# Routing moved into the first head, experts spread over all heads, and the low halves of the norm summed on GpSimd

### What is the reference?

```python
# attention: 8 key/value heads, 2 query heads each, 128 wide
qk = q @ k.T / sqrt(128); a = qk**2 * exp(logG[t] - logG[s])   # causal
logG = cumsum(log_sigmoid(6.906768 + xn @ Wg))
norm = a.sum(-1) + 1e-6
y = (a @ v) / norm; s = y @ Wc + bc
# experts: 32 routed (top 6, out of the best 4 of 8 groups) and 2 shared, each 256 -> 128 -> 256
s = sigmoid(xn @ Wr.T + br); group_w = top2(s by group).sum()
w = s[picked] / (s[picked].sum() + 1e-20) * 2.5
h = relu(xn @ W1.T)**2 @ W2.T; acc += gate[:, e] * h
```

### What does the change do?

The table of experts by head is new: two in head 0, four in head 1, five each in heads 2 to 5, four in head 6, three in head 7, and one in the tail. The router's score is taken in the opening, its picking and weights in head 0, and the gates are stored at the end of head 0. Two of the four value products of the second half move into the opening. GpSimd adds the low halves of a over the key chunks (384, 256 and 128 columns wide), and the norm reads the first 128 columns of a_lo and the sum, instead of all four chunks of a_lo. The weighing runs ahead of the norm. In the opening the tokens are loaded in four parts, the decay sums are built up in PSUM, ScalarE instead of GpSimd writes xn, twelve more idle matmuls stand behind the token turns, and the decay is released and masked chunk by chunk.

```diff
--- before.py
+++ after.py
@@ -37,17 +37,16 @@
 SLOTS = 5
 
 
+FILLED = ("  x x", " xxxx", "xxxxx", "xxxxx", "xxxxx", "xxxxx", "xxxx ", "xxx  ")
+
+
 def fills(h):
 
-    if h == 1:
-        return [0, None, None, 1, None]
-    if h == 2:
-        return [None, None, 2, 3, 4]
-    return [5 + (h - 3) * SLOTS + s for s in range(SLOTS)] if 3 <= h < HKV else [None] * SLOTS
-
-
-LAST_IN = fills(HKV - 1)[-1]
-TAIL = range(LAST_IN + 1, N0)
+    done = sum(there.count("x") for there in FILLED[:h])
+    return [done + FILLED[h][:s].count("x") if FILLED[h][s] == "x" else None for s in range(SLOTS)]
+
+
...
+WARM_UP, WARM_TURN, WARM_NORM = 10, 6, 14
 AHEAD_W = 3
 
 COL_AT = {"bu": 0, "bv": 2, "bg1": 4, "bg2": 5, "conv0": 7, "conv1": 9, "conv2": 11, "conv_b": 13, "bc": 15}
...
@@ -444,12 +448,12 @@
                 load_ahead(step + 2)
                 if h + 1 < HKV:
                     load_wc(h + 1)
-                if h == 1:
-                    store_gates(ex0, E0, 1)
-                    load_gates(ex0, 0)
                 load_ahead(step + 3)
                 load_next_gates(ex0, f[3])
                 load_ahead(step + 4)
+                if h == 0:
+                    store_gates(ex0, E0, 1)
+                    load_gates(ex0, 0)
                 load_next_gates(ex0, f[4])
                 load_ahead(step + 5)
             for n, e in enumerate(TAIL):
...
@@ -482,6 +486,8 @@
                     for k in range(KC):
                         mm = pe.transpose(turned(n)[:, k, at:at + P], norm_tok[:, t, k * P:(k + 1) * P], ident[:, :])
                     mm.then_inc(tok_turned, 1)
+                    if t % 2:
+                        keep_warm(WARM_TURN)
 
             def layernorm():
@@ -541,8 +547,8 @@
                     pe.wait_ge(qk_ready, 3 * h + turn)
                 else:
                     after(pe, out_added, KC * (h - 1))
-                    if h == 2:
-                        pe.wait_ge(rt_copied, 1)
+                if h == 1 and turn == 2:
+                    pe.wait_ge(rt_copied, 1)
                 for k in range(KC):
                     at = (k * (REP + 1) + n) * DH
                     mm = product3(pe, proj_bank(h, turn), w(w_hi, "qk", h, at), w(w_lo, "qk", h, at),
@@ -573,14 +579,14 @@
 
                 i = h * REP + q
                 if i == 0:
-                    pe.wait_ge(decay_raw, 1)
+                    pe.wait_ge(decay_raw, TT)
                 after(pe, fixed, 3 * (i - 1) + 2)
-                pe.wait_ge(a_ready, h * NSCORE + (NSCORE if q else 4))
                 for j, (_, width) in enumerate(CHUNKS):
                     at = A_AT[j, q]
                     pe.matmul(norm_ps[:, T - width:T], ones_r[:, :], a_hi[:, at:at + width], start=(j == 0), stop=False)
-                    mm = pe.matmul(norm_ps[:, T - width:T], ones_r[:, :], a_lo[:, at:at + width], start=False, stop=(j == TT - 1))
-                mm.then_inc(summed, 1)
+                pe.matmul(norm_ps[:, 0:P], ones_r[:, :], a_lo[:, A_AT[0, q]:A_AT[0, q] + P], start=False, stop=False)
+                pe.wait_ge(lo_summed, LO_ADDS * (i + 1))
+                pe.matmul(norm_ps[:, P:T], ones_r[:, :], lo_sum[:, q], start=False, stop=True).then_inc(summed, 1)
 
             def weigh(h, q):
 
@@ -590,6 +596,7 @@
                 if q == 0 and h == HKV // 2:
                     pe.wait_ge(v_ready, 2 * TT)
                 after(pe, y_ready, i)
+                pe.wait_ge(a_ready, h * NSCORE + (NSCORE if q else 4))
                 head = slice(h * DH, (h + 1) * DH)
                 for j, (_, width) in enumerate(CHUNKS):
                     at = A_AT[j, q]
@@ -614,14 +621,17 @@
 
             def decay_sums():
                 pe.wait_ge(logg_ready, 1)
-                pe.matmul(one_ps[:, 0, 0:small], upto[:, :], logg[:, :], start=True, stop=True).then_inc(sums_ready, 1)
-                pe.matmul(one_ps[:, 1, 0:small], ones[:, :], logg[:, :], start=True, stop=True).then_inc(sums_ready, 1)
+                pe.matmul(one_ps[:, 0, 0:small], upto[:, :], logg, start=True, stop=False)
+                for j in range(1, TT):
+                    mm = pe.matmul(one_ps[:, 0, j * HKV:small], ones[:, :], logg[:, 0:small - j * HKV], start=False, stop=(j == TT - 1))
+                mm.then_inc(sums_ready, 1)
 
             def turn_g():
 
+                pe.wait_ge(g_ready, 1)
+                pe.matmul(norm_ps, ones[:, :], g_diag, start=True, stop=True).then_inc(g_spread, 1)
                 pe.wait_ge(g_ready, 3)
-                pe.transpose(y_ps[:, 0:P], g[:, :], ident[:, :]).then_inc(g_turned, 1)
-                pe.matmul(norm_ps, ones[:, :], g_diag, start=True, stop=True).then_inc(g_spread, 1)
+                pe.transpose(y_ps[:, 0:P], g, ident[:, :]).then_inc(g_turned, 1)
 
             def turn_gates(stage, weight, bank):
                 pe.wait_ge(rt_gates, stage + 1)
@@ -740,46 +750,45 @@
             project(0, 0)
             project(0, 1)
             values(0, [2])
-            decay_sums()
             project(0, 2)
             values(0, [3])
+            decay_sums()
+            values(1, [0])
             turn_g()
+            values(1, [1])
             for h in range(HKV):
                 f, last = fills(h), h == HKV - 1
                 scores(h, 0)
                 scores(h, 1)
                 if h == 0:
-                    values(1, [0])
+                    values(1, [2])
                 fill(f[0])
                 scores(h, 2)
                 scores(h, 3)
                 if h == 0:
-                    values(1, [1])
+                    values(1, [3])
                 fill(f[1])
                 scores(h, 4)
-                norm(h, 0)
                 weigh(h, 0)
                 scores(h, 5)
+                norm(h, 0)
                 if h:
                     output(h - 1, 0)
-                else:
-                    values(1, [2])
                 fill(f[2])
                 if h:
                     output(h - 1, 1)
-                if h == 1:
-                    pe.wait_ge(out_added, KC)
-                    turn_gates(0, weight0, proj_ps)
                 if not last:
                     project(h + 1, 0)
-                if h == 0:
-                    values(1, [3])
                 fill(f[3])
                 if not last:
                     project(h + 1, 1)
...
@@ -948,14 +959,18 @@
             act.wait_ge(absz_ready, 1)
             act.activation(u[:, :], absz[:, :], ACT.Exp, scale=-1.0).then_inc(u_ready, 1)
             v_high(0, [1])
+            act.wait_ge(rt_logit, 1)
+            act.activation(score[:, :, :], weight0[:, :, :], ACT.Exp, scale=-1.0).then_inc(rt_score_ready, 1)
             split_hi(4)
             qk_high(0, 0)
-            split_hi(5)
             qk_high(0, 1)
             v_high(0, [2])
+            split_hi(5)
             qk_high(0, 2)
             v_high(0, [3])
+            v_high(1, [0])
             decays(0)
+            v_high(1, [1])
             for h in range(HKV):
                 f, last, step = fills(h), h == HKV - 1, h * (SLOTS + 1)
                 if h:
@@ -965,38 +980,32 @@
                 square(h, 1)
                 split_ahead(step)
                 if h == 0:
-                    v_high(1, [0])
-                    act.wait_ge(rt_logit, 1)
-                    act.activation(score[:, :, :], weight0[:, :, :], ACT.Exp, scale=-1.0).then_inc(rt_score_ready, 1)
-                if h == 1:
-                    act.wait_ge(rt_scaled, 1)
-                    act.activation(masked[:, :, 0:E0], score[:, :, :], ACT.Ln).then_inc(rt_ln, 1)
-                    act.wait_ge(rt_ln, 1)
-                    act.activation(masked[:, :, 0:E0], masked[:, :, 0:E0], ACT.Exp, scale=-0.5).then_inc(rt_root, 1)
+                    v_high(1, [2])
                 square_first(f[0])
                 square(h, 2)
                 square(h, 3)
                 split_ahead(step + 1)
                 if h == 0:
-                    v_high(1, [1])
+                    v_high(1, [3])
                 square_first(f[1])
                 square(h, 4)
+                square(h, 5)
                 log_norm(h, 0)
                 invert(h, 0)
-                square(h, 5)
                 y_high(h, 0)
                 if not last:
                     decays(h + 1)
                 split_wc(h)
                 split_ahead(step + 2)
+                square_first(f[2])
                 if h == 0:
-                    v_high(1, [2])
-                square_first(f[2])
+                    act.wait_ge(rt_scaled, 1)
+                    act.activation(masked[:, :, 0:E0], score[:, :, :], ACT.Ln).then_inc(rt_ln, 1)
+                    act.wait_ge(rt_ln, 1)
+                    act.activation(masked[:, :, 0:E0], masked[:, :, 0:E0], ACT.Exp, scale=-0.5).then_inc(rt_root, 1)
                 split_ahead(step + 3)
                 if not last:
                     qk_high(h + 1, 0)
-                if h == 0:
-                    v_high(1, [3])
                 square_first(f[3])
```

(166 more changed lines are left out.)

23 lines of the change are left out of this document (12 added, 11 removed).

### What did one profiled run look like?

One profiled execution on the slowest core, in us unless ns is written; L12 is line 12 of the kernel. 1 busy time (PEld: TensorE's weight loads), 2 busy tenths in 40 slices (PEclk: granted clock), 3 DMA queues, 4 the chain that ended last, 5 costly groups with the idle time before them and its releaser, 6 DMA issues.

```text
span 450.3 us, 5046 instructions; the slowest of 8 cores (442.9 to 450.3 us)
## 1 busy us (share of the span) xinstructions
PE 384.0 (85%) x1707; PEld 308.6 (69%) x1707; DVE 274.2 (61%) x490; ACT 237.5 (53%) x431; POOL 138.3 (31%) x133
## 2 busy tenths in 40 slices
PE   4976748568597997998998898899989999999994
PEld 4754636346476885885786786777867868888883
DVE  5674565653654765765766667577547696744434
ACT  3525252543445657567576486575645854454432
POOL 3602130131005124224224224222420236645451
PEclk9866877677879999999999999999999999999998
DMA  5403120002202322421421540432330217463401
GB/s 159 128 1 131 35 71 0 23 27 79 89 1 82 116 95 96 138 106 54 145 94 25 174 141 14 151 95 69 120 105 0 71 38 234 142 204 125 161 1 47
DMA packets 17498, 40.38 MB, mean 90 GB/s; under 512 B 2528, under 2 KB 3264, under 8 KB 17472
## 3 DMA queue, kind: packets, MB, share of 16 engines
q1 hardware_dynamic: 17472, 40.05, 27.8%
HBM read 39.40 MB, written 0.64 MB: 89 GB/s over the span
## 4 chain that ended last, share of the span: by engine, by line
PE 72%; DVE 16%; ACT 8%; issue 3%; DMA 1%; POOL 0%; SPq 0%; DVEq 0%
PE ring_ps L120 15%; PE ring_ps L122 13%; PE ring_ps L121 13%; PE acc_ps L120 6%; PE acc_ps L121 5%; PE acc_ps L122 5%; PE one_ps L582 3%; PE one_ps L581 2%; PE one_ps L120 2%; PE one_ps L121 2%; PE one_ps L122 2%; DVE qk_lo L1245 1%; DVE xn L1289 1%; ACT qk_hi L862 1%; DMA scratch<-in_x_tok 1%
## 5 line engine op out<-in xcount | busy, mean ns | idle before, releaser
L1510 POOL TENSOR_TENSOR w_lo<-w_raw,w_hi 128x512 fp32r<-128x512 f32 (+1 forms) x59 | 89.5, 1521 | 154.4 <-ACT w_hi L802 154.4
L120 PE MATMUL ring_ps<-xn_hi,w_hi 128*128 128x512 f32 (+1 forms) x208 | 84.9, 408 | 19.8 <-DVE qk_lo L1245 14.9
L122 PE MATMUL ring_ps<-xn_hi,w_lo 128*128 128x512 f32 (+1 forms) x208 | 82.7, 398 | 0.0
L121 PE MATMUL ring_ps<-xn_lo,w_hi 128*128 128x512 f32 (+1 forms) x208 | 82.6, 397 | 0.0
L120 PEld LDWEIGHTS ring_ps<-xn_hi,w_hi 128*128 128x128 f32 x208 | 40.3, 194 | 33.1 <-DVE qk_lo L1245 18.8
L867 ACT ACTIVATE a_hi<-ring_ps 128x512 fp32r<-128x512 f32 (+2 forms) x48 | 25.2, 525 | 57.4 <-DVE ring_ps L1256 57.4
L802 ACT ACTIVATE w_hi<-w_raw 128x512 fp32r<-128x512 f32 (+1 forms) x69 | 48.9, 709 | 3.0 <-DMA w_raw<-in_w_e 2.2
L122 PEld LDWEIGHTS ring_ps<-xn_hi,w_lo 128*128 128x128 f32 x208 | 40.5, 195 | 8.8
L121 PEld LDWEIGHTS ring_ps<-xn_lo,w_hi 128*128 128x128 f32 x208 | 40.6, 195 | 7.0
L1526 POOL TENSOR_SCALAR_AFFINE_SELECT scratch<-scratch 128x128 f32<-128x128 f32 x32 | 8.2, 292 | 100.6 <-ACT scratch L856 100.6
L120 PE MATMUL ring_ps<-qk_hi 128*128 128x512 f32 (+2 forms) x48 | 20.2, 420 | 21.6 <-DVE a_lo L1261 21.0
(11 more groups left out here) (234 smaller groups left out, 867.7 us busy)
## 6 DMA issues: line engine op xcount, KB each, us to landing
scratch<-gates SPq DMA_DIRECT2D x24, 512.0 KB, 4.5
w_raw<-in_w_e SPq DMA_DIRECT2D x34, 256.0 KB, 2.6
w_raw<-in_w_e SPq DMA_DIRECT2D x20, 384.0 KB, 3.3
w_raw<-in_w_qk SPq DMA_DIRECT2D x8, 384.0 KB, 3.7
wc_raw<-in_w_c SPq DMA_DIRECT2D x8, 256.0 KB, 2.9
scratch<-g_rows SPq DMA_DIRECT2D x7, 256.0 KB, 3.6
w_raw<-in_w_v SPq DMA_DIRECT2D x4, 256.0 KB, 3.9
w_raw<-in_w_mix SPq DMA_DIRECT2D x3, 256.0 KB, 2.9
```

The source lines that it names most:

```text
L120: pe.matmul(out, w_hi, x_hi, start=first, stop=False)
L121: pe.matmul(out, w_hi, x_lo, start=False, stop=False)
L122: return pe.matmul(out, w_lo, x_hi, start=False, stop=last)
L1510: pool.tensor_tensor(w_lo[:, p % W_SLOTS, 0:width], w_raw[:, p % RAW_SLOTS, 0:width], w_hi[:, p % W_SLOTS, 0:width].bitcast(F32), ALU.subt ...
```

### What were the times without the change?

| | |
|---|---|
| median of 3 runs | 451.87 us (449.88 to 452.04) |
| profiled execution, own time | 451.98 us |
| its span, slowest core (all cores) | 450.3 us (442.9 to 450.3) |
| PE busy | 384.0 us, 85% |
| PEld busy | 308.6 us, 69% |
| DVE busy | 274.2 us, 61% |
| ACT busy | 237.5 us, 53% |
| POOL busy | 138.3 us, 31% |

### What was predicted before the run?

Waits and the clock were taken to bound 33 to 151 us, TensorE itself the five heads after. Terms: -5.4 (head 7) - 6.0 - 5 - 3 - 5.4 (norm) + 3 = -21.8, so 430 us; range 420 to 441.

### Did it help?

Slower: a run takes 1.4% more time than it did.

The changed kernel took 457.85 us (median of 4, 457.35 to 475.49) beside 451.96 us for the kernel before: ratio 1.0142, 95% interval 1.0098 to 1.0187. It is slower, where 430 us was forecast.

A forecast was written before the change was run, and what follows sets the result against it.

The forecast's parts named there:

- some of it reaches TensorE, +3 over the full heads: Full heads: weighing ahead of the norm delays VectorE's division; where head and fill are tight, TensorE loses 3 us.
- foreseen as 1.5: End of each head: VectorE's division comes about 1.5 us later because weighing runs ahead of the norm.
- 768 columns less per norm, -5.4 us: All 16 norm products: each reads 768 columns less, saving 0.34 us, -5.4 in all.
- (foreseen -3): Head 0: two value projections leave, one and a half experts come, decay ready by chunk; 14 us idle shrink, -3.
- (foreseen -5): Heads 1 and 2: five more experts move into their idle time, yet they get 5 us shorter.
- (foreseen -5.4): Head 7: gives up two experts of 2.72 us each, -5.4 us.
- (foreseen -6.0): Tail: four experts leave (-10.9 us), but the last division's 4.9 us is exposed, so -6.0.
- The 69 us for these two heads: Heads 1 and 2: from 74 us to 69, twice a full head plus something for a late-rising clock.
- The way to slower that was named: Each of 8 heads: GpSimd's sums and the later division stall some 3.5 us, about 458 us; chance of slower 0.03.

### Why was the prediction wrong?

**The main cause.** The change put each norm behind its weighing on TensorE, and with it the chain of logarithm, exponential, refinements and division on ScalarE and VectorE that TensorE then waits for. Taking both norms back ahead of their weighings, reading all of a_lo, with GpSimd's sums still made and read by nobody and the rest of the change kept, gave 432.8 us against 457.9: 0.958 of the kernel before instead of 1.014. Split up: the second query head's norm 14.9 us (this swap alone took the ratio from 1.014 to 0.981), the first one's 7.3 us (440.2 to 432.8 us on one chip, without sums or with sums that nobody reads; here the lists of ScalarE and VectorE went back as well), the products that wait for the sums 2 to 3 us (0.981 with the sums, 0.975 without, on two chips). The swap of the second query head's norm made in the kernel before, the other way, cost it 12 us (457.1 to 469.3 us).

**The step that failed: "some of it reaches TensorE, +3 over the full heads".** The prediction took TensorE itself to bound the full heads, and let only a part of the later division reach it. In the kernel before TensorE was busy for 156 of the 169 us from 151 to 320 us, and still the chain norm, logarithm, exponential, two refinements, division, split of y had just room beside the weighing. From the high half of the last projection to the low half of y, the kernel before took 5.4 us (181.8 to 187.2) and the changed one 7.0 (184.0 to 191.0). The 1.6 us were foreseen as 1.5. What failed was how much of them TensorE feels. Most came through: 0.8 us of wait for an expert's low half and 0.3 for its gating at each head end, and with this norm alone taken back a full head was 1.3 us shorter. The first query head's order was not priced at all. It added 0.8 us at the second output product, because the addition that frees its bank stands behind the first query head's division in VectorE's list. A full head grew from 34.7 to 36.7 us. Outside the full heads nothing was set down for the late norms. Beside the kernel with both norms in place, heads 3 to 6 lost 7.3 us where 3 were foreseen, and the rest of the kernel 17.9: the opening and head 0 6.1, heads 1 and 2 4.6, head 7 6.4, the tail 0.9. Head 1 paid more than a full head: 37.4 to 40.4 us at a granted clock of 0.95 to 0.87 with both norms late, 34.9 to 36.0 us at 1.00 to 0.95 with the second one back.

**768 columns less per norm, -5.4 us: wrong as a gain.** The columns did go, but the last norm of a full head fell only from 1.23 us (181.59 to 182.82) to 0.98 (185.62 to 186.60), 0.25 us where 0.34 were foreseen, and TensorE's busy time in heads 3 to 6 stayed (127.0 and 127.3 us). With the second query head's norm in its old place the sums left a full head 0.3 us shorter (35.4 against 35.7), where 0.68 were foreseen. In head 7, where little stands ahead of the last norm, TensorE waited 3.5 us for GpSimd, and the whole kernel was 2 to 3 us slower with the sums than without.

**The opening, the routing in head 0 and the table of experts: right, and near in size.** With both norms back in place, the stages against the kernel before on the slowest cores were: opening and head 0 -2.9 us (foreseen -3), heads 1 and 2 -6.1 (foreseen -5), heads 3 to 6 +0.4, head 7 -4.2 (foreseen -5.4), tail and the rest -6.6 (foreseen -6.0). Together -19.3, foreseen -19.4. That closeness is partly luck. The single stages miss by up to 1.2 us, and the early ones depend on the core: by the median of the eight cores heads 1 and 2 gained 2.3 us. The 69 us for these two heads were built on a full head of 33.8 us, an average over five heads; four of them take 34.8 and head 7, which projects no next head, takes 28.2. Twice 34.8 is the 69.5 that was measured, with nothing left for the clock. Spreading the experts was worth 7 us even under the late norms (the old table in the changed kernel: 1.030 instead of 1.014).

**The way to slower that was named** was a stall of 3.5 us in every head by GpSimd's sums and the later division, 458 us in all, given 3 chances in 100. The time came out there, 457.9, with the late norms as its main cause and the sums for 2 to 3 us of 25. That the number fits is luck: a full head grew by 2.0 us and not by 3.5, and head 7 and the early heads lost more.

The Trainium skill, "Perfetto Trace Analysis", section "Optimization Strategies", says that when the matmul engine idles for other engines, the ones on the critical path are to be sped up. The trace agrees from the other side: 4.7 us less matmul time and a longer serial chain through ScalarE and VectorE gave a slower kernel.

### What carries over to other kernels?

A product that starts a serial chain over other engines (a norm, a maximum, a reduction) belongs ahead of the products that its result only meets at the end, even where it then has to read more: here 0.3 us of matmul per norm, against 1.2 to 1.3 us that a full head gets longer by one late norm at its end (34.8 to 36.0 us, and 35.4 to 36.7). Before an operation is moved later, count the chain from it to the next thing TensorE needs, and also what stands behind it in each other engine's list: a division that is late holds every entry after it, here the addition that frees a PSUM bank. When parts of a change act on the same path, run each alone; a gain of 19 us was hidden here behind a loss of 25. Taking work out of a stage that waits for other engines may save nothing: with both norms late, head 7 took 30.5 us with five experts and 30.4 with three, and with both in their old place 28.2 and 24.0.

### What did the runs show of the hardware?

VectorE took longer over the same instruction beside GpSimd's work. The subtraction for an expert's low half, both of whose inputs lie in SBUF, was busy 31.3 us over 34 instructions before the change and 38.6 after. GpSimd's added sums are the smaller part of this: without them, both norms in place, it was 37.0 us, and with the sums made and unread 37.8 on the slowest core, at the same ratio to the kernel before (0.958), so the part that they add cost nothing. Whether the rest costs time is not shown. Without the sums, too, every one of the 34 that took 1.3 us or more lay beside a weight split of GpSimd's; where GpSimd did nothing it took 0.68 us. One pair in the kernel before (start us, us):

```profile
145.18 1.29 POOL L1510 TENSOR_TENSOR w_lo<-w_raw,w_hi 128x512 fp32r<-128x512 f32 x1 [4.06 <-ACT w_hi L802]
145.23 1.79 DVE L1307 TENSOR_TENSOR h_lo<-scratch,h_hi 128x512 fp32r<-128x512 f32 x1
```

The Trainium skill, "SBUF — State Buffer", section "SBUF: two separate sides", says that a VectorE operation with two SBUF inputs and a GpSimd operation that reads SBUF take one port pair by an exclusive lock, so that one of them blocks. The trace agrees: the 1.79 us are near the 1.24 left of the split and 0.68 together.

A wait can cost more than its own length, by the clock. In the changed kernel the last slot of head 6 is empty, and with the late norm TensorE stood idle for 3.5 us at the start of head 7. The windows from there on, core 0:

```profile
301.00:304.00 3.00, 0.00 (x0) 0.00 (x0) 2.27 (x4) 1.64 (x5) 0.00 (x0) 0.87 0.01 3
304.00:307.00 3.00, 2.67 (x8) 2.32 (x9) 2.19 (x5) 2.15 (x5) 1.28 (x1) 0.50 0.00 0
307.00:310.00 3.00, 3.00 (x9) 2.32 (x8) 1.53 (x4) 2.08 (x6) 0.94 (x1) 0.50 0.37 87
310.00:313.00 3.00, 3.00 (x16) 2.59 (x16) 2.71 (x4) 1.06 (x2) 2.32 (x3) 0.99 0.50 124
```

The clock fell from the 2.4 to the 1.2 GHz level (0.50), and one matmul of 512 columns followed the next in 0.43 us instead of 0.23. Head 7 took 30.4 us at a mean granted clock of 0.82. With the same experts and both norms in place the wait at that point was 1.6 us, the clock stayed at 1.00 and the head took 24.0 us. All waits of TensorE in the head came to 6.9 us and to 2.4 us, 4.5 apart, and the head is 6.4 us longer.
